# Two-layer attention with a mixing matrix: where the first queries wait for x's low part, and how the last tile's rows leave

**Profile.** One profiled execution on the slowest core, in us unless ns is written; L12 is line 12 of the kernel. 1 busy time (PEld: TensorE's weight loads), 2 busy tenths in 40 slices (PEclk: granted clock), 3 DMA queues, 4 the chain that ended last, 5 costly groups with the idle time before them and its releaser, 6 DMA issues.

```text
span 440.0 us, 6705 instructions
## 1 busy us (share of the span) xinstructions
PE 432.4 (98%) x2184; PEld 366.1 (83%) x2184; DVE 346.5 (79%) x626; ACT 275.4 (63%) x449; POOL 188.1 (43%) x199
## 2 busy tenths in 40 slices
PE   8999999999999999999999999999999999999995
PEld 7888887888888888887879888888888888888885
DVE  3767999777677677799954699688588878888894
ACT  4665576667354766693522668567677757777762
POOL 1200003344144444456883004555155535555793
PEclk9999999999999999999999999999999999999999
DMA  8948888889798879888031579888978987898631
GB/s 260 251 122 239 245 234 233 236 227 243 205 231 237 226 211 241 236 230 185 0 97 48 164 218 257 234 240 238 254 182 244 245 238 210 220 240 232 209 89 48
DMA packets 47042, 90.18 MB, mean 205 GB/s; under 512 B 9372, under 2 KB 19488, under 8 KB 42912
## 3 DMA queue, kind: packets, MB, share of 16 engines
q1 hardware_dynamic: 46288, 89.62, 75.6%
q10 hardware_dynamic: 656, 0.14, 0.2%
q0 software_dynamic: 64, 0.00, 0.0%
HBM read 63.25 MB, written 25.69 MB: 202 GB/s over the span
## 4 chain that ended last, share of the span: by engine, by line
PE 79%; DVE 9%; DMA 3%; ACT 3%; POOL 2%; issue 2%; SPq 1%; POOLq 0%; DVEq 0%; ACTq 0%
PE psum L1094 34%; PE psum L1114 15%; PE psum L1148 13%; PE psum L1151 8%; PE psum L1071 4%; PE psum L1061 4%; DVE chunk_max L751 2%; DVE turned L813 2%; DVE mix L781 1%; DMA band_scratch<-mix 1%; POOL ring L349 1%; DVE probs L775 1%; DMA turned<-x_columns 1%; ACT probs L494 1%; POOL x1T L373 1%
## 5 line engine op out<-in xcount | busy, mean ns | idle before, releaser
L349 POOL TENSOR_TENSOR ring<-turned,ring 128x512 fp32r<-128x512 f32 x116 | 153.2, 1352 | 221.2 <-ACT ring L485 221.2
L1094 PE MATMUL psum<-x_hl,q_hl 128*128 128x512 f32 x768 | 181.0, 390 | 0.5 <-ACT probs L494 0.3
L1094 PEld LDWEIGHTS psum<-x_hl,q_hl 128*128 128x128 f32 x768 | 142.6, 188 | 30.3 <-issue 1.7
L494 ACT ACTIVATE probs<-psum,exp_bias 128x2048 f32<-128x2048 f32 x32 | 63.1, 1973 | 87.5 <-DVE exp_bias L761 87.4
L1114 PE MATMUL psum<-ring,v_hl 128*128 128x512 f32 x384 | 90.2, 391 | 0.4 <-POOL ring L349 0.2
L781 DVE SCALAR_TENSOR_TENSOR mix<-probs,inv_sum,mix 128x512 f32<-128x512 f32 x124 | 87.1, 765 | 1.1
L751 DVE TENSOR_REDUCE chunk_max<-psum 128x1 f32<-128x512 f32 x128 | 80.4, 678 | 7.4 <-PE psum L1094 7.1
L1114 PEld LDWEIGHTS psum<-ring,v_hl 128*128 128x128 f32 x384 | 71.6, 188 | 16.7 <-POOL ring L349 1.9
L503 ACT ACTIVATE bands<-mix 32x512 f32<-32x512 f32 x124 | 77.9, 628 | 10.6 <-DVE mix L781 7.8
L485 ACT ACTIVATE ring<-turned 128x512 fp32r<-128x512 f32 x128 | 71.9, 622 | 19.3 <-PE psum L1114 8.5
L813 DVE STREAM_TRANSPOSE turned<-bands 128x512 f32<-128x512 f32 x124 | 77.0, 678 | 2.6 <-ACT bands L503 1.3
(11 more groups left out here) (87 smaller groups left out, 278.4 us busy)
## 6 DMA issues: line engine op xcount, KB each, us to landing
mix<-adj SPq DMA_DIRECT2D x128, 256.0 KB, 5.5
band_scratch<-mix SPq DMA_DIRECT2D x60, 192.0 KB, 4.0
bands<-band_scratch SPq DMA_DIRECT2D x60, 192.0 KB, 2.9
band_scratch<-mix SPq DMA_DIRECT2D x60, 128.0 KB, 3.8
bands<-band_scratch SPq DMA_DIRECT2D x60, 128.0 KB, 2.7
band_scratch<-mix SPq DMA_DIRECT2D x60, 64.0 KB, 3.6
bands<-band_scratch SPq DMA_DIRECT2D x60, 64.0 KB, 2.7
y<-x_columns SPq DMA_DIRECT2D x8, 256.0 KB, 3.3
```

What stands on the lines that cost most here:

```text
L349: pool.tensor_tensor(ring_block(jj, 1), turned_block(jj), ring_block(jj, 0).bitcast(F32), ALU.subtract).then_inc(pool_lo, 1)
L494: nc.scalar.activation(to, of, ACT.Exp, bias=exp_bias[:, n % 2:n % 2 + 1], scale=1.0, accum_out=row_sum[:, n % 2:n % 2 + 1]).then_inc(expe ...
L1094: ins = nc.tensor.matmul(psum[:, c, :], q_hl[:, gg % 2, a, jc, t * P:(t + 1) * P], x_hl[:, b, jc, c * BANK:(c + 1) * BANK], start=(i == 0 ...
```

**Timings so far.**

| | before |
|---|---|
| median of 3 runs | 443.01 us (441.2 to 444.27) |
| the profiled execution's own time | 441.8 us |
| span of the profiled execution | 440.0 us |
| TensorE matmul busy | 432.4 us (98%) |
| VectorE busy | 346.5 us (79%) |
| ScalarE busy | 275.4 us (63%) |
| GpSimd busy | 188.1 us (43%) |
| chain that ended last | TensorE 79%, VectorE 9%, DMA 3%, ScalarE 3% |

**Computes.**

```python
def _layer(x, cooccur, wq, bq, wk, bk, wv, bv, scale):
    q = x @ wq.T + bq
    k = x @ wk.T + bk
    v = x @ wv.T + bv
    att = softmax(einsum('ac,bc->ab', q, k) * scale, axis=-1)
    att = att + cooccur
    return relu(att @ v)

scale = 1.0 / sqrt(256)
h = _layer(x, adj, wq0, bq0, wk0, bk0, wv0, bv0, scale) + (x @ wres.T + bres)
h = _layer(h, adj, wq1, bq1, wk1, bk1, wv1, bv1, scale) + h
out = layernorm(x + h)              # over the 256 features, eps 1e-5
```

**Patch.** The first queries (group 0) waited, before any product, for both low-part blocks of x's first 512 columns. They now wait there for the two high-part blocks, and for the low part ahead of the first product that reads it. In this group the order of the products is high by high, high by low of x, low of m by high of x; with two matmuls each, the first that reads the low part is the third matmul. The last tile's rows leave as one transfer of 64 partitions on each of the two queues in place of two transfers of 32; the final count that SyncE waits for is fitted to that.

```diff
@@ SyncE
             store(ALL - 2, 1)
             sp.wait_ge(last_normed, 1)
-            for i in range(BANDS // 2):
-                sp.dma_start(out_groups[GROUPS - 1, i, :, GROUP - 1], band(rows_of(ALL - 1), i)[:, GROUP - 1])\
-                    .then_inc(stored_of(ALL - 1), DMA)
-            for k in range(GROUP):
-                sp.wait_ge(stored[k], BANDS * DMA * (3 if k == GROUP - 1 else 2))
+            sp.dma_start(out_groups[GROUPS - 1, 0:2, :, GROUP - 1], rows_of(ALL - 1)[0:2 * BAND, GROUP - 1])\
+                .then_inc(stored_of(ALL - 1), DMA)
+            for k in range(GROUP - 1):
+                sp.wait_ge(stored[k], 2 * BANDS * DMA)
+
+            sp.wait_ge(stored[GROUP - 1], (2 * BANDS + 2) * DMA)
@@ ScalarE
             act.wait_ge(last_normed, 1)
-            for i in range(BANDS // 2, BANDS):
-                act.dma_start(out_groups[GROUPS - 1, i, :, GROUP - 1], band(rows_of(ALL - 1), i)[:, GROUP - 1])\
-                    .then_inc(stored_of(ALL - 1), DMA)
+            act.dma_start(out_groups[GROUPS - 1, 2:4, :, GROUP - 1], rows_of(ALL - 1)[2 * BAND:, GROUP - 1])\
+                .then_inc(stored_of(ALL - 1), DMA)
@@ TensorE, queries
                 if gg == 0:
                     pe.wait_ge(m_hi, 1)
-                    pe.wait_ge(x_lo, CC)
+                    pe.wait_ge(x_hi, CC)
                 else:
                     pe.wait_ge(m_lo, 2 * layer + 1)
...
                     for i, (a, b) in enumerate(PARTS if gg else (PARTS[0], PARTS[2], PARTS[1])):
+                        if gg == 0 and jc == 0 and b:
+                            pe.wait_ge(x_lo, CC)
                         if gg == 0 and jc == 0 and a:
                             pe.wait_ge(m_lo, 1)
```

**Outcome.** Run time went up by 0.69%.

The changed kernel takes 445.21 us (median of 10 runs, 443.65 to 445.78), the kernel before 441.99 us (median of 10 runs, 441.2 to 444.27). The ratio is 1.0069 with a 95% interval of 1.0052 to 1.0086: about 3 us slower. The first three runs of the kernel before gave the median of 443.01 us that the prediction starts from; all ten give 441.99 us. The profiled span grew by 2.8 us, from 440.0 to 442.8 us; that execution took 444.63 us.

What follows compares the result with a forecast made beforehand. The prediction took TensorE, or the chain following it, to bound the kernel where the change acts. From 443.01 us it took 0.3 us for the start and 0.3 us for the end: 442.4 us, range 440.8 to 443.8 us.

Steps and rivals of the forecast that it cites:

- The start: First queries: begin near 9.68 us instead of 10.04, no new wait; 0.36 us idle goes, 0.3 us of gain lasts.
- The end: Last tile's stores: the second issue on each queue falls away; of its 0.4 us, 0.3 us is kept as gain.
- The strongest way to the other side: Long loop waits more from upset SyncE queue order, or final 64-partition transfers land over half a microsecond later; about 444.5 us.

**Why the prediction was wrong.**

The main cause, as the runs showed it: the last two stores are slow because the outermost dimension of their destination became 2, and a transfer then runs on 2 of the 16 DMA engines. The last tile's bands lie 512 rows apart in the output, so a transfer of two bands writes two blocks of 32 rows. In the trace the closing 4-byte packets per transfer went from 16 to 2, and while data flowed the mean busy share of the engines from eight or nine tenths to one. With the single transfers alone the kernel took 445.0 us, ratio 1.0065 (1.0041 to 1.0089), and from their issue to the end of the span 5.6 us, against 2.6 us before; with the new waits alone it took 441.62 us, ratio 0.999 (0.9975 to 1.0005). With 64 partitions and 64 KB per transfer kept, and only the destination laid out as 64 rows one behind another, in a scratch tensor in DRAM, the kernel came back to a ratio of 0.9999 (0.9984 to 1.0014); with two blocks of 32 rows in a scratch tensor it was at 1.0048 (1.0028 to 1.0067).

The rate follows the number of engines: 128 KB went at up to 50 GB/s with two blocks, 96 GB/s with four (one transfer of all 128 rows on SyncE's queue) and 193 GB/s with eight, about 24 GB/s for each engine. It does not go on in proportion: with 16 engines the kernel before reached 280 GB/s, 17.5 GB/s for each. The two queues did not bring separate engines: in the 0.3 us of the changed kernel in which both moved data they got 51 GB/s together, and ScalarE's almost alone got 48 GB/s afterwards. So the two transfers shared what two engines carry, and their data went nearly one behind the other, SyncE's until about 440.8 us and ScalarE's from about 440.5 us. The rule of the Trainium skill, page "DMA: Bandwidth & Descriptors", section "Why a DMA increments its semaphore by 16 and not by 1", that the engines are the largest divisor up to 16 common to the outer dimensions of source and destination, fits all of these: 2, 4 and 8 blocks gave 2, 4 and 8 small packets per transfer, and 64 contiguous rows, like the 32 of the kernel before, gave 16.

Point by point:

- The start: the first queries were to begin near 9.68 us without a new wait, and 0.3 us of the 0.36 us to last. The idle time of 0.39 us did go: the queries began at 9.38 us in the changed kernel and at 9.72 us with the new waits alone, and their twelve matmuls took 3.02 and 3.03 us, as before (3.00 us). The path ahead of the last stores was 0.2 us shorter in the profiled execution, but that is within what traces of kernels with the same start differ by (1.5 us). In the times it is not resolved: with the new waits alone the ratio was 0.999, and its interval takes in both no gain and a gain of 1.1 us (0.0025 of 442 us). The size was plausible; it is neither confirmed nor contradicted.
- The end: one transfer twice as large was to take only a little longer to issue and to land, so that 0.3 us of the second issue's 0.4 us were won. This is the step that failed. It carried the landing time of 1.7 us over from transfers with 32 rows outermost to one with two blocks outermost, and reckoned with bytes, not with the engines that carry them. In place of 0.3 us won, 3.0 us were lost between the first issue and the end of the span: the data began to flow 1.2 us after the first issue instead of 0.8 us, and flowed for 3.6 us instead of 0.85 us.
- Even with all 16 engines the 0.3 us did not show: with 64 contiguous rows in a scratch tensor the one issue per queue took 0.48 to 0.53 us and its transfer landed after 1.9 to 2.2 us, and from issue to end of span it took 2.7 us in the trace, against 2.6 us with two transfers of 32 rows per queue. The times of that run, with an interval of 0.9984 to 1.0014, do not resolve 0.3 us.
- The strongest way to the other side was said to be that the transfers of 64 partitions land over half a microsecond later than the pairs of 32, or that the earlier start upsets the order in the long loop: about 444.5 us. The first half named the right place, without the mechanism, and its size was a guess: it stood 1.5 us above the base of 443.01 us, and the measured 445.21 us is 3.2 us above the kernel before and outside the range of 440.8 to 443.8 us. The second half is ruled out as the source of the 3 us by the run with the new waits alone.
- A time within 1% of the kernel before was given a chance of 0.95: the change of 0.69% is within it, but on the other side of the forecast.

Not settled: at the start of the slow transfers the packets came at less than the later rate (8 to 50 GB/s in the first 1.8 us, with two engines), and ScalarE's data began only near 440.5 us, 3.2 us after its issue began and just before SyncE's ended. That they waited behind SyncE's on the same engines fits this, but no run here took it apart.

**What to carry to other kernels.**

Before merging transfers, look at the outermost dimension of both access patterns, not only at partitions and bytes: a merge that puts a dimension of 2 outermost left two of 16 engines at work here and cost 3 us for 128 KB. In a trace, the number of 4-byte packets per transfer and the busy share of the DMA engines show it at once. At the very end of a kernel, where nothing covers a store, even a well-spread single transfer won nothing here over two short ones.

**What was unexpected of the hardware.**

- Issuing took longer where the destination lay in blocks, most of all on ScalarE's queue: 0.53 us with 64 contiguous rows, but 1.37 us with two blocks and 1.41 us with eight; on SyncE's queue 0.48 us against 0.66 and 0.71 us. Blocks and fewer than 16 engines came together in all these runs, so which of the two lengthens the issue is open. The Trainium skill, page "DMA: Bandwidth & Descriptors", section "Why a DMA increments its semaphore by 16 and not by 1", says that with fewer than 16 engines the issuing sequencer writes the rest of the semaphore's count itself; a longer issue is in line with that, though no run separated it.
- With eight of 16 engines the kernel was no slower than before (ratio 0.9993, 0.9981 to 1.0004) in spite of that longer issue, though in its trace the time from the first issue to the end of the span was 3.0 us, against 2.6 us before. It took 5.6 us with two engines, 3.9 us with four (one transfer of 128 rows) and 2.7 us with 64 contiguous rows on 16: most of the loss came from having so few as two.
